# Label loads by tile on all partitions, and one split of h moved by one chunk

### What does this kernel compute?

```python
# N = 5000 nodes, F = 128 features, C = 16 classes
h = relu(layernorm(x))                     # 5000 x 128
adj = adj * (y @ y.T)                      # y is one-hot: keep edges inside a class
row_l1 = maximum(sum(abs(adj), axis=1), 1e-12)
out = x + 0.9 * ((adj / row_l1) @ h) + 0.1 * h0
```

### What was edited?

The transposed labels arrive as an array of 128 rows: each of the first eight tiles of 512 columns has 16 rows of its own, in the first 512 columns of the array; the last three tiles stand in 48 rows of the second 512 columns. They are loaded by two DMAs, the second behind the first part of x, into the `neg` buffer instead of `m_ring`. The weights become eight 128 x 128 matrices, each with the values 1 to 16 in one tile's 16 rows and zero elsewhere; VectorE makes them from an iota of GpSimd. The first root of ScalarE comes behind eight tiles of labels instead of four. The third part of h is split by GpSimd behind the sign pass of chunk 3 instead of chunk 2; ScalarE's order of the ReLUs (`H_AT`) stays.

```diff
+LABEL_TILE = 512
+def label_tiles_of(n, p):
+    ends = [columns_of(g, n, p) for g in range(len(GROUP))]
+    return [(g, i - at, min(LABEL_TILE, end - i)) for g, (at, end) in enumerate(ends) for i in range(at, end, LABEL_TILE)]
...
     H_AT = (-1, -1, 2, 5, 9)
+    SPLIT_AT = (-1, -1, 3, 5, 9)
...
+    YT = P // C
...
-        yt_sb = m_ring[0:C, :, :].rearrange("c s i -> c (s i)")[:, 0:2 * N]
+        yt_sb = neg[:, 0, :, :].rearrange("p b i -> p (b i)")[:, 0:4 * LABEL_TILE]
...
-            sp.dma_start(yt_sb.bitcast(F32), y_t[:, :]).then_inc(yt_loaded, 16)
+            sp.dma_start(yt_sb[:, 0:2 * LABEL_TILE].bitcast(F32), y_tiles[:, 0:LABEL_TILE]).then_inc(yt_loaded[0], 16)
             load_x(0)
+            sp.dma_start(yt_sb[0:over, 2 * LABEL_TILE:4 * LABEL_TILE].bitcast(F32), y_tiles[0:over, LABEL_TILE:],
+                         ).then_inc(yt_loaded[1], 16)
             sp.dma_start(y_sb[:, :, :], y[:, :, :]).then_inc(y_loaded, 16)
...
-            nc.gpsimd.iota(class_col[:, :], pattern=[[0, 1]], base=1, channel_multiplier=1).then_inc(pool_step, 1)
-            pool.wait_ge(pool_step, 1)
-            nc.gpsimd.tensor_copy(class_w[:, :], class_col[:, 0:1].to_broadcast([C, P])).then_inc(class_w_ready, 1)
+            nc.gpsimd.iota(class_of[:, :], pattern=[[-C, YT]], base=1, channel_multiplier=1).then_inc(pool_step, 1)
...
                 for n in range(len(H_PARTS)):
-                    if (0, H_AT[n]) == (g, c):
+                    if (0, SPLIT_AT[n]) == (g, c):
                         split_part(n)
...
-                if k == tiles_through[0]:
+                if k == YT:
                     find_root(0)
...
-                nc.tensor.matmul(ps[:, k % LABEL_BANK, 0:w], class_w[:, :], yt_sb[:, 2 * i0 + 1:2 * (i0 + w):2],
+                if k % YT == 0:
+                    pe.wait_ge(yt_loaded[k // YT], 16)
+                rows = slice(0, P if k < YT else over)
+                at = 2 * LABEL_TILE * (k // YT)
+                nc.tensor.matmul(ps[:, k % LABEL_BANK, 0:w], class_w[rows, k % YT, :], yt_sb[rows, at + 1:at + 2 * w:2],
                                  start=True, stop=True).then_inc(labels_spread, 1)
...
+            def make_class_weights():
+                dve.wait_ge(pool_step, 1)
+                wait_own(nc.vector.tensor_scalar(class_pos[:, :], class_of[:, :], 0.0, None, ALU.max))
+                wait_own(nc.vector.scalar_tensor_tensor(class_one[:, :], class_pos[:, :], float(C), class_pos[:, :],
+                                                        ALU.is_le, ALU.mult))
+                nc.vector.tensor_copy(class_w[:, :, :], class_one[:, :].rearrange("p (t o) -> p t o", o=1).to_broadcast(
+                    [P, YT, P])).then_inc(class_w_ready, 1)
...
+            make_class_weights()
             find_variance(0)
```

More of the change, by code:

```diff
@@ L4, with columns_of, build_masked_adjacency @@
 from concourse import mybir
-def build_masked_adjacency(nc, x, adj_t, rem, h0, y, y_t, out, *, N):
+GROUP = [15, 15, 10]
+FIRST = [0, 15, 30]
+LABEL_TILE = 512
+def columns_of(g, n, p):
+    return FIRST[g] * p, min(n, (FIRST[g] + GROUP[g]) * p)
+def label_tiles_of(n, p):
+    ends = [columns_of(g, n, p) for g in range(len(GROUP))]
+    return [(g, i - at, min(LABEL_TILE, end - i)) for g, (at, end) in enumerate(ends) for i in range(at, end, LABEL_TILE)]
+def build_masked_adjacency(nc, x, adj_t, rem, h0, y, y_t, y_tiles, out, *, N):
     F32, BF16, F16 = mybir.dt.float32, mybir.dt.bfloat16, mybir.dt.float16
@@ L20, in build_masked_adjacency @@
     PER_BANK = 3
-    GROUP = [15, 15, 10]
     NG = len(GROUP)
-    FIRST = [sum(GROUP[:g]) for g in range(NG)]
-    WIDTH = [min(N, (FIRST[g] + GROUP[g]) * P) - FIRST[g] * P for g in range(NG)]
+    WIDTH = [end - at for at, end in (columns_of(g, N, P) for g in range(NG))]
     GW = max(WIDTH)
@@ L47, in build_masked_adjacency @@
     ALPHA, EPS_L1, EPS_LN = 0.1, 1e-12, 1e-5
-    LAB_N = 512
+    YT = P // C
     RK = 500
@@ L100, in build_masked_adjacency @@
         class_row = sb("class_row", [P, C], F32)
-        class_col = sb("class_col", [C, 1], I32)
-        class_w = sb("class_w", [C, P], BF16)
+        class_of = sb("class_of", [P, YT], I32)
+        class_pos = sb("class_pos", [P, YT], F32)
+        class_one = sb("class_one", [P, YT], F32)
         label_col = sb("label_col", [P, B], F32)
@@ L135, in build_masked_adjacency @@
         y_tmp = out_sb[:, 0:B * C // F, :].rearrange("p b f -> p (b f)").rearrange("p (b c) -> p b c", c=C)
-        yt_sb = m_ring[0:C, :, :].rearrange("c s i -> c (s i)")[:, 0:2 * N]
+        yt_sb = neg[:, 0, :, :].rearrange("p b i -> p (b i)")[:, 0:4 * LABEL_TILE]
+        class_w = h_full[:, 0, :, :].rearrange("p b f -> p (b f)").bitcast(BF16)[:, 0:YT * P].rearrange(
+            "p (t i) -> p t i", i=P)
         g_adj, g_m, g_abs, g_h = (a_ring[:, s, 0, 0:P] for s in range(4))
@@ L140, in build_masked_adjacency @@
         g_yi, g_yj = a_ring[0:C, 0, 1, 0:P], a_ring[0:C, 1, 1, 0:P]
-        y_loaded, yt_loaded = sem("y_loaded"), sem("yt_loaded")
+        y_loaded = sem("y_loaded")
+        yt_loaded = [sem(f"yt_loaded{n}") for n in range(2)]
         h0_loaded = [sem(f"h0_loaded{n}") for n in range(2)]
@@ L171, in build_masked_adjacency @@
         block = ctx.enter_context(nc.Block())
-        label_tiles = [(g, i, min(LAB_N, WIDTH[g] - i)) for g in range(NG) for i in range(0, WIDTH[g], LAB_N)]
+        label_tiles = label_tiles_of(N, P)
+        over = (len(label_tiles) - YT) * C
         tiles_through = [sum(t[0] <= g for t in label_tiles) for g in range(NG)]
@@ L441, in _ @@
         def _(pe):
-            pe.wait_ge(yt_loaded, 16)
             pe.wait_ge(class_w_ready, 1)
@@ L446, in _ @@
                     pe.wait_ge(labels_narrow, k - LABEL_BANK + 1)
-                i0 = FIRST[g] * P + i
-                nc.tensor.matmul(ps[:, k % LABEL_BANK, 0:w], class_w[:, :], yt_sb[:, 2 * i0 + 1:2 * (i0 + w):2],
+                if k % YT == 0:
[3 more added lines that the diff above has]
+                nc.tensor.matmul(ps[:, k % LABEL_BANK, 0:w], class_w[rows, k % YT, :], yt_sb[rows, at + 1:at + 2 * w:2],
                                  start=True, stop=True).then_inc(labels_spread, 1)
@@ L739 @@
     adj_t[:, :n] = adj.T
+    y_tiles = np.zeros((p, 2 * LABEL_TILE), y.dtype)
+    classes = y.shape[1]
+    for k, (g, i, w) in enumerate(label_tiles_of(n, p)):
+        at = FIRST[g] * p + i
+        row, half = k % (p // classes) * classes, k // (p // classes) * LABEL_TILE
+        y_tiles[row:row + classes, half:half + w] = y[at:at + w].T
     nc = bacc.Bacc("TRN2", target_bir_lowering=False, num_devices=1)
@@ L748 @@
         "y_t": np.ascontiguousarray(y.T),
+        "y_tiles": y_tiles,
     }
```

### Where does the old version spend its time?

One profiled execution on the slowest core, in us unless ns is written; L12 is line 12 of the kernel. 1 busy time (PEld: TensorE's weight loads), 2 busy tenths in 40 slices (PEclk: granted clock), 3 DMA queues, 4 the chain that ended last, 5 costly groups with the idle time before them and its releaser, 6 DMA issues.

```text
span 282.6 us, 10226 instructions
## 1 busy us (share of the span) xinstructions
PE 240.2 (85%) x4653; PEld 231.8 (82%) x4653; DVE 248.4 (88%) x241; ACT 218.9 (77%) x211; POOL 212.1 (75%) x105
## 2 busy tenths in 40 slices
PE   2454898977989998979898699999979799999991
PEld 0154898967989998979898699989979799999891
DVE  0999999998998799899866699999699999898985
ACT  3694899999885668789555578777589999898980
POOL 7098479999999766499999999977586397546440
PEclk9998699999999997999999979999979999999997
DMA  7999999999999999999999999999999999999912
GB/s 184 428 401 402 423 417 414 422 421 349 417 419 417 417 419 415 421 415 421 416 421 418 419 419 419 418 417 418 418 402 355 378 382 356 417 416 414 410 44 93
DMA packets 18106, 109.28 MB, mean 387 GB/s; under 512 B 1304, under 2 KB 1384, under 8 KB 18048
## 3 DMA queue, kind: packets, MB, share of 16 engines
q1 hardware_dynamic: 17072, 103.93, 91.3%
q10 hardware_dynamic: 576, 2.62, 2.3%
q0 software_dynamic: 416, 2.09, 1.8%
HBM read 105.89 MB, written 2.62 MB: 384 GB/s over the span
## 4 chain that ended last, share of the span: by engine, by line
DMA 38%; POOL 19%; PE 16%; DVE 14%; issue 9%; ACT 2%; SPq 0%; POOLq 0%; DVEq 0%; ACTq 0%
DMA a_ring<-adj_t 36%; POOL neg L317 14%; DVE m_ring L609 8%; PE ps L461 7%; PE ps L463 6%; POOL out_sb L325 3%; DVE stats L577 3%; PE ps L495 2%; DMA x_sb<-x 2%; ACT h_full L364 1%; DVE out_sb L654 1%; ACT junk L400 1%; DVE ps L604 1%; POOL rem_same L303 1%; ACT out_sb L391 1%
## 5 line engine op out<-in xcount | busy, mean ns | idle before, releaser
L609 DVE SCALAR_TENSOR_TENSOR m_ring<-ps,label_col,a_ring 128x1920 bf16<-128x1920 uint8 (+2 forms) x118 | 221.4, 1934 | 21.6 <-DMA a_ring<-adj_t 19.6
L461 PE MATMUL ps<-h_sb,m_ring 128*128 128x129 f16 x1560 | 196.5, 224 | 20.2 <-DVE m_ring L609 11.0
L400 ACT ACTIVATE junk<-a_ring 128x3840 uint8<-128x3840 uint16 (+3 forms) x60 | 174.5, 2916 | 43.9 <-DMA a_ring<-adj_t 43.7
L463 PE MATMUL ps<-h_sb,m_ring 128*128 128x128 f16 x1560 | 196.3, 226 | 0.0
L317 POOL TENSOR_SCALAR neg<-a_ring 128x3840 bf16<-128x3840 f32 (+1 forms) x53 | 160.0, 3031 | 45.1 <-DMA a_ring<-adj_t 44.9
L461 PEld LDWEIGHTS ps<-h_sb,m_ring 128*128 128x128 bf16 x1560 | 156.4, 101 | 23.6 <-DVE m_ring L609 13.1
L463 PEld LDWEIGHTS ps<-h_sb,m_ring 128*128 128x128 bf16 x1560 | 154.8, 99 | 0.1
L495 PE MATMUL ps<-h_sb,neg 128*128 128x1 f16 x1440 | 43.5, 163 | 8.9 <-POOL neg L317 8.8
L495 PEld LDWEIGHTS ps<-h_sb,neg 128*128 128x128 bf16 x1440 | 41.3, 96 | 10.3 <-POOL neg L317 10.3
L376 ACT ACTIVATE h_full<-x_sb,shift,rstd 128x128 f32<-128x128 f32 x40 | 15.8, 479 | 0.2 <-DVE shift L598 0.2
L409 ACT ACTIVATE junk<-a_ring 128x2320 uint8<-128x2320 f32 (+2 forms) x7 | 13.3, 1906 | 0.0
(11 more groups left out here) (68 smaller groups left out, 61.6 us busy)
## 6 DMA issues: line engine op xcount, KB each, us to landing
a_ring<-adj_t SPq DMA_DIRECT2D x38, 1920.0 KB, 18.4
a_ring<-adj_t SPq DMA_DIRECT2D x19, 1160.0 KB, 11.0
x_sb<-x SPq DMA_DIRECT2D x4, 640.0 KB, 16.4
h_full<-h ACTq DMA_DIRECT2D x4, 640.0 KB, 9.2
a_ring<-adj_t SPq DMA_DIRECT2D x2, 960.0 KB, 18.0
result<-out_sb POOLq DMA_DIRECT2D x2, 960.0 KB, 10.9
a_ring<-adj_t SPq DMA_DIRECT2D x1, 580.0 KB, 10.0
result<-out_sb SPq DMA_DIRECT2D x1, 384.0 KB, 2.3
```

The source lines that it names most:

```text
L400: nc.scalar.activation(junk[k % 2][:, 0:nb * w].rearrange("p (b i) -> p b i", i=w), a_u16[:, q % SLOTS, 0:nb, 0:2 * w:2], ACT.Copy, accum_ ...
L461: nc.tensor.matmul(acc(k, 0, W1), m, h_sb[:, b, 0:W1], start=(b == 0 and k % PER_BANK == 0), stop=False, skip_group_check=True)
L463: mm = nc.tensor.matmul(acc(k, 0, F), m, h_sb[:, b, W1:W], start=False, stop=(b == NB - 1), skip_group_check=True)
L609: nc.vector.scalar_tensor_tensor(m_ring[:, at % MR, i:i + w], label_row[g][:, i:i + w], label_col[:, b:b + 1], a_ring[:, q % SLOTS, b % 2, ...
```

### How long did it take before?

| | before |
|---|---|
| median of three runs | 283.6 us |
| the profiled execution | 284.37 us |
| its span | 282.6 us |
| mean granted TensorE clock | 0.964 |
| busy: TensorE / VectorE / ScalarE / GpSimd | 240.2 / 248.4 / 218.9 / 212.1 us |
| moved by DMA | 109.28 MB, mean 387 GB/s |
| chain that ended last | DMA 38%, GpSimd 19%, TensorE 16%, VectorE 14% |

### Faster or slower?

About level: a run takes 0.25% less time than it did.

The changed kernel took 282.9 us (median of 20 runs, 282.6 to 284.06) against 283.66 us before (20 runs), a ratio of 0.9975 with a 95% interval of 0.9966 to 0.9983. It is faster, by 0.76 us by the medians (0.5 to 1.0 us by the interval), about a third of the 2.2 us that were forecast.

The account below looks back on a forecast made before the run. The prediction took the kernel to be bound by its loads: 283.6 us before, minus 2.3 for the hole at the start, plus 0.1 for about 40 KB of larger arrays, gives 281.4 us, range 280.2 to 283.1.

Parts of the forecast that it names:

- What makes the gain: Start of the load stream: labels on 128 partitions fill the early gap, so the whole stream and the end move forward.
- the size of the hole: Load stream from 2 to 5 us: 0.285 MB moved where 418 GB/s would carry 1.25, worth 0.97 MB or 2.3 us.
- One rate from 84 to 254 us: Load stream in the long stretch: DMA share 1.02 and 417 to 418 GB/s, falling only at 269 to 272 us.
- The old label load is slow: Kernel start: 312.5 KB of labels onto 16 partitions take 4.8 us to land, with x and first adjacency loads queued behind.
- The weights on VectorE, which "waits for x anyway": Kernel start: label weights move to VectorE, which waits for x anyway; label sums and x come together earlier; no price given.
- The moved split at nothing: GpSimd's third split of h: a sign pass fills most of a 4.26 us wait, priced at nothing since loads never run dry.
- A fall of TensorE's clock in the last group: Strongest opposing case: TensorE's granted clock falls in the last group, ending at about 285.5 us; slower by over 0.5%: 0.05.

### Why was the prediction right and wrong?

**What makes the gain: as forecast.** The kernel is bound by its loads, and a lead of the loads at the start comes out at the end. The main cause of the gain of 0.76 us is that the labels no longer hold up the first loads. The changed kernel moves 0.40 MB more in its first ten microseconds (299 GB/s in place of 259), 0.96 us at 418 GB/s or 0.86 us after the larger labels, and VectorE gets a chunk late in the second group 0.95 us earlier (203.61 us, before 204.56). Single executions differ: that chunk came at 204.56 and 204.05 us in two traces with the old label loads, and at 203.61, 203.45 and 203.55 us in three with the new ones, 0.77 us earlier in the mean, which is close to the gain of the medians. That the lead itself does it is shown by the kernel without any label load (its masks are not the reference's, but every engine has the same instructions): there the computation starts at the same time as in the changed kernel (first mask at 14.03 and 14.02 us), the chunk comes another 1.16 us earlier, and the time falls from 282.9 to 281.85 us. With the new labels and the split as before the median was 283.01 us against 283.55, with an interval from 0.8 us faster to 0.1 us slower; whether the split adds something to the gain of the labels is not decided.

**The step that failed: the size of the hole.** The prediction priced the hole that the old labels leave in the stream, from 2 to 5 us, at 2.3 us (0.97 MB), as if the new labels let the loads run at 418 GB/s there. By the bytes it was worth 0.96 us in the pair of profiled executions, and 0.6 to 1.0 us over two executions with the old label loads and three with the new. Up to 5 us the old kernel had moved 0.525 MB and the new one 0.951 MB, 0.43 MB more. Two errors make up the rest of the 0.97 MB:

- The window was cut to the hole: 0.22 MB, 0.5 us. In the microsecond before it, from 1 to 2 us, the old kernel stands with 240 GB/s, the new one with 20. The old labels were 16 long rows whose bytes are counted where their transfers begin: 480 GB/s from 1.5 to 2.0 us and 160 from 2.0 to 2.5 make up all of their 0.32 MB, although they landed at about 5.57 us. So the hole looked emptier than it was.
- The full rate was taken from 2 us on: 0.32 MB, 0.8 us. The new stream runs at 245 and 289 GB/s until 4 us and reaches 397 then, 0.93 MB where 418 GB/s would carry 1.25. Without any labels it is 133 from 2 to 3 us and 394 and 399 after, again 0.93 MB. So this slow start was not the labels' to give back.

The run without labels gives the bound: it is 1.7 us faster than the kernel before (283.55 to 281.85), and that counts the labels' 312.5 KB themselves, 0.77 us at 418 GB/s. A gain of 2.2 us was more than the old label load cost in all.

**One rate from 84 to 254 us: read too widely.** The forecast took the loads to move 417 to 418 GB/s over that whole stretch. In the kernel before they do so from 84 to 170 us and from 248 to 254, but the rate is 351 GB/s from 212 to 218 us and 354 and 350 from 224 to 236. Why it dips there stays open. The lead outlives it: at the end of the last group's first piece it is 1.20 us in the pair of profiled executions (274.74 us, before 275.94).

**The old label load is slow: as forecast.** 312.5 KB on 16 partitions took 4.8 us to land; 256 KB on 128 partitions took 3.0 us, and x behind them landed at about 6.0 us in place of 6.9. The Trainium skill ("SBUF — State Buffer", Door 1: The DMA port swizzle) says that partitions 0 to 15 reach 4 of 16 DMA ports, for some 109 GB/s. The trace does not contradict it and does not measure it: from issue to landing the old labels come to 67 GB/s, the start and the landing counted in, and no row shows their rate while they moved. The number of partitions and the length of a row (20,000 bytes, now 2,048) changed together, so the runs do not tell which of the two made the load slow.

**The weights on VectorE, which "waits for x anyway": wrong, without a price.** VectorE's first weight instruction, on 128 x 8 elements, took 4.96 us and ended within 0.02 us of GpSimd's memset of 5,000 columns. The label sums began 1.47 us later than before and the statistics of x 0.9 us after x had landed. With the memset put behind the weights the instruction took 0.76 us and the first mask came at 13.03 us, a microsecond earlier, and the kernel took 283.23 us, not less than the 282.9 of the change. The start of the computation was not what set the time.

**The moved split at nothing: right, as far as it goes alone.** With the split alone moved the kernel took 283.86 us against 283.55 (ratio 1.0006, 0.9997 to 1.0015). The pass that it lets GpSimd do earlier is given back 14 us later, as a wait of 3.42 us before the next split, since ScalarE's ReLUs come when they came.

**A fall of TensorE's clock in the last group: seen, and small.** The forecast named a fall that would make the kernel end at about 285.5 us, some 4 us behind the forecast time. In the profiled execution after the change the granted clock was 0.50, the lower level of 1.2 GHz in place of 2.4, in the windows from 220 to 222 us, in the last group; in the microsecond before it fell, from 218 to 219 us, TensorE was busy for 0.04 us. Before the change it was 0.50 from 208 to 210 us, late in the second group; from 206 to 207 us TensorE had been busy for 0.17 us. What the fall cost is seen beside the execution with the new labels and the split put back, whose granted clock was 1.00 from 203.5 to 274 us: from the chunk late in the second group to the end of the last group's first piece it took 70.92 us (203.45 to 274.37), the changed kernel 71.13 us (203.61 to 274.74). By these two executions the fall cost about 0.2 us.

### What carries over to other kernels?

Where a stream of loads bounds the kernel, size a hole in it by the bytes moved from the first issue to a point behind the hole, the same in both kernels, and subtract the slow start that the stream shows without the suspected load as well. A window that holds only the hole counted it too large here. Leave the suspected load out once: its whole price is the bound for whatever a better layout of it can bring. And where the gain is as small as the difference between two executions (0.5 us at one chunk here), read a lead from several traces of each kind.

### What did the runs show that was not expected?

A small VectorE instruction can be held off by a row of GpSimd memsets. The first weight instruction (128 x 8 elements) stands as started at 1.09 us, ahead of the long memset at 1.70 us, and still ended with that memset, at 6.05 and 6.03 us; with the long memset issued later it ended at 1.86 us, when the short memsets ahead of it were done (the last of them at 1.83 us). The Trainium skill ("SBUF — State Buffer", Who interferes with whom) says that VectorE's copies and tensor_scalar instructions can take a port pair that it shares with GpSimd, and that whoever issues first keeps it for the whole instruction. The two runs fit a block and not a slowdown (4.96 against 0.76 us, and the end with the memset's); the order of the starts differs from the rule, since the instruction that the trace shows as started first waited for one that started after it. Which resource was held no run here shows.
